# Mixture of experts in 40 units of 128 slots, weights loaded as f32 and cast by VectorE

## The edit

- 40 units of 128 slots stand in for the 23 blocks of 256: eight runs of five units, run r for expert r. Units of an expert beyond five go to free places in other runs.
- The weights of run r+1 are loaded during run r by the SP queue as f32, in 16 pieces of 1 MB, into three staging buffers (`wst`); VectorE casts them to bf16 into the other half of the weight buffers, four pieces in each of the run's first four units. Piece n is asked for when the cast of piece n-3 is done.
- The casts of W2 in DRAM and the last expert's loads at the end of attention are gone. POOL's weight gathers stay for units 1 to 4 of each run, with out-of-bounds indices where the unit belongs to the expert of the unit ahead of it.
- zT, hT, the y accumulators in PSUM and the yb buffers are double for units of 128 slots; a PSUM bank holds four gelu inputs of 128 columns. b1's table is made in five steps. The index calculation is longer.

```diff
 @block.sync
-            e.wait_ge(s_m2, 16 * 22)
+            for r in range(2):
+                e.dma_start(out=b2s[r][:, :], in_=...).then_inc(s_b2r[r], 16)
+            e.wait_ge(s_idx, 1)
+            for r in range(1, NRUN):
+                for k in range(NPC):
+                    n = NPC * (r - 1) + k
+                    if n == 2:
+                        e.wait_ge(s_b1, 5)
+                    if n >= 3:
+                        e.wait_ge(s_cv, n - 2)
+                    src = w1_in if k < 8 else w2_in
+                    r0 = r * 256 + (k % 8) // 4 * 128
+                    e.dma_start(out=wst[n % 3][:, :], in_=src[r0:r0 + 128, k % 4 * 2048:k % 4 * 2048 + 2048]
+                                ).then_inc(s_ws[n % 3], 16)
...
+            e.wait_ge(s_m2, 16 * (NU - CAP))
             (load of x1f)
 @block.gpsimd
-                if it >= 16 and (it - 16) % 5 == 0 and ncast < 56:
-                    e.wait_ge(s_sc, 2 * it + 1)
-                    r0 = 32 * ncast
-                    e.dma_start(out=w2b[r0:r0 + 32, :], in_=w2_in[256 + r0:288 + r0, :], max_dma_last_dim=4096
-                                ).then_inc(s_cw, 16)
-                    ncast += 1
...
-            e.wait_ge(s_pv, NST)
-            end_w2(0)
-            end_w2(1)
-            end_w1(1)
...
+            for u in range(NU):
+                n = u + 1
+                same = n if n < NU and n % CAP else None
+                if u + 5 < NU:
+                    list_gather(u + 5)
+                if u >= 1:
+                    y_scatter(u - 1)
+                    if u % CAP:
+                        b2_gather(u)
+                if same:
+                    w_gather(same, 0)
+                    w_gather(same, 1)
+                if u + 3 < NU:
+                    z_gather(u + 3)
+                if same:
+                    w_gather(same, 2)
+                    w_gather(same, 3)
 @block.tensor
-            for p in range(NPL):
-                h = p % 2
-                e.wait_ge(s_te, 2 * (p + 1))
+            for u in range(NU):
+                h = u // CAP % 2
+                e.wait_ge(s_te, u + 1)
                 for fc in range(16):
+                    n = 16 * u + fc
                     if fc % 8 == 0:
-                        e.wait_ge(s_wf[h][fc // 8], 16 * (p // 2 + 2 - h))
-                    if 16 * p + fc >= 2:
-                        e.wait_ge(s_ge, 16 * p + fc - 1)
+                        loaded(u, fc // 8)
+                    if n >= 8 and n % 4 == 0:
+                        e.wait_ge(s_ge, n - 4)
+                    bk, c0 = 4 + n // 4 % 2, n % 4 * 128
                     for cc in range(8):
                         w0 = (fc // 4) * 4096 + cc * 512 + (fc % 4) * 128
-                        r = e.matmul(PB[4 + fc % 2][:, 0:256], W1s[h][:, w0:w0 + 128],
-                                     zT[h][:, cc * 256:(cc + 1) * 256], start=(cc == 0), stop=(cc == 7))
+                        r = e.matmul(PB[bk][:, c0:c0 + 128], W1s[h][:, w0:w0 + 128],
+                                     zT[u % 2][:, cc * 128:(cc + 1) * 128], start=(cc == 0), stop=(cc == 7))
                     r.then_inc(s_h, 1)
-                if p + 1 < NPL:
-                    turn(p + 1)
-                if p >= 1:
-                    e.wait_ge(s_ye, 4 * p)
+                if u + 1 < NU:
+                    turn(u + 1)
+                if u >= 2:
+                    e.wait_ge(s_ye, 2 * (u - 1))
                 for fc in range(16):
...
-                    for i in range(2):
-                        for hs in range(2):
-                            r = e.matmul(PB[2 * i + hs][:, :], ...)
+                    for hs in range(2):
+                        r = e.matmul(PB[2 * (u % 2) + hs][:, :], hT[u % 2][:, fc * 128:(fc + 1) * 128],
+                                     W2s[h][:, fc * 1024 + hs * 512:fc * 1024 + hs * 512 + 512],
+                                     start=(fc == 0), stop=(fc == 15))
                     r.then_inc(s_m2, 1)
 @block.vector
+            def casts(u):
+
+                run, i = u // CAP + 1, u % CAP
+                if run >= NRUN or i >= 4:
+                    return
+                if i == 0 and run >= 2:
+                    e.wait_ge(s_m2, 16 * CAP * (run - 1))
+                for k in range(4 * i, 4 * i + 4):
+                    n = NPC * (run - 1) + k
+                    dst = W1s[run % 2] if k < 8 else W2s[run % 2]
+                    e.wait_ge(s_ws[n % 3], 16 * (n // 3 + 1))
+                    e.tensor_copy(dst[:, k % 8 * 2048:k % 8 * 2048 + 2048], wst[n % 3][:, :]).then_inc(s_cv, 1)
+
+            for u in range(4):
+                tokens(u)
             turned(0)
+            tokens(4)
             e.wait_ge(s_b1a, 16)
+            for k in range(5):
+                e.tensor_tensor(ap(b1t, 0, [[128, 8], [8, 16], [1, 8]]), ap(oneh, 64 * k, [[8, 8], [0, 16], [1, 8]]),
+                                ap(b1a, 0, [[0, 8], [1, 16], [16, 8]]), ALU.mult)
+                e.drain()
+                e.reduce_sum(b1p[:, 128 * k:128 * (k + 1)], ap(b1t, 0, [[8, 128], [1, 8]]), axis=AX).then_inc(s_b1, 1)
+                e.drain()
+            u_stored(e)
+            for u in range(NU):
+                r, i = u // CAP, u % CAP
+                casts(u)
+                if u + 1 < NU:
+                    turned(u + 1)
+                e.wait_ge(s_b2r[r % 2], 16 * (r // 2 + 1))
+                if i:
+                    e.wait_ge(s_b2g[r % 2], 16 * ((CAP - 1) * (r // 2) + i))
+                e.wait_ge(s_m2, 16 * (u + 1))
+                if u >= 2:
+                    e.wait_ge(s_ad, 16 * (u - 1))
+                for hs in range(2):
+                    e.tensor_tensor(yb[u % 2][:, hs * 512:hs * 512 + 512], PB[2 * (u % 2) + hs][:, :],
+                                    b2s[r % 2][:, hs * 512:(hs + 1) * 512], ALU.add).then_inc(s_ye, 1)
+                e.drain()
+                e.tensor_scalar(yb[u % 2][:, :], yb[u % 2][:, :], lst[:, 16 * u + 1:16 * u + 2], None, ALU.mult
+                                ).then_inc(s_y, 1)
+                if u + 5 < NU:
+                    tokens(u + 5)
```

More of the change, by code:

```diff
@@ L21 @@
 NC4 = 4
-NPL = 23
-BSZ = 256
-TABR = 7 * 2048 + NPL * BSZ
+NRUN = 8
+CAP = 5
+NU = NRUN * CAP
+TABR = E * 2048 + 128
 SPARE = 256
+NPC = 16
 KB = 1024
@@ L252, in build_core_program @@
         tdat = vt("tdat", [128, 128], F32, 174 * KB + 576)
-        xsc = vt("xsc", [128, 640], F32, 131 * KB)
+        xsc = vt("xsc", [128, 1152], F32, 140 * KB)
         W1s = [vt("W1a", [128, 16384], BF16, 0), vt("W1b", [128, 16384], BF16, 64 * KB)]
         W2s = [vt("W2a", [128, 16384], BF16, 32 * KB), vt("W2b", [128, 16384], BF16, 96 * KB)]
-        yb = [vt("yb%d" % i, [128, 2048], F32, (132 + 8 * i) * KB) for i in range(2)]
-        hT = vt("hT", [128, 4096], BF16, 148 * KB)
-        b2s = [vt("b2a", [128, 1024], F32, 156 * KB), vt("b2b", [128, 1024], F32, 160 * KB)]
@@ L261, in build_core_program @@
[L261 to L274, removed]
+        lst = vt("lst", [128, 16 * NU], F32, 128 * KB)
+        yb = [vt("yb%d" % i, [128, 1024], F32, (132 + 4 * i) * KB) for i in range(2)]
+        b1t = vt("b1t", [128, 1024], F32, 140 * KB)
+        b2s = [vt("b2a", [128, 1024], F32, 160 * KB), vt("b2b", [128, 1024], F32, 148 * KB)]
@@ new lines, in build_core_program @@
+        hT = [vt("hT%d" % i, [128, 2048], BF16, (152 + 4 * i) * KB) for i in range(2)]
+        zg = [vt("zg%d" % i, [128, 1024], BF16, (164 + 2 * i) * KB) for i in range(4)]
+        zT = [vt("zTa", [128, 1024], BF16, 172 * KB), vt("zTb", [128, 1024], BF16, 174 * KB)]
+        wst = [vt("wst%d" % i, [128, 2048], F32, k * KB) for i, k in enumerate((194, 176, 140))]
+        b1p = vt("b1p", [128, 16 * NU], F32, 186 * KB)
+        toki = vt("toki", [128, NU], I32, 188 * KB + 512)
+        oneh = vt("oneh", [128, 8 * NU], F32, 188 * KB + 768)
@@ L276, in build_core_program @@
+        idx = vt("idx", [128, 4 * NU], I32, 190 * KB + 64)
+        fst = vt("fst", [128, 16 * 20], F32, 190 * KB + 768)
+        x1f = vt("x1f", [128, 16384], F32, 0)
+        accf = vt("accf", [128, 16384], F32, 64 * KB)
         ident = bfc[:, 0:128]
@@ L326, in build_core_program @@
         s_idx = sem("s_idx")
-        s_wf = [[sem("s_wf%d_%d" % (h, q)) for q in range(4)] for h in range(2)]
-        s_ls, s_lq = [sem("s_ls0"), sem("s_ls1")], [sem("s_lq0"), sem("s_lq1")]
-        s_cw = sem("s_cw")
+        s_w0 = [sem("s_w0_%d" % q) for q in range(4)]
+        s_ws = [sem("s_ws%d" % k) for k in range(3)]
+        s_cv = sem("s_cv")
+        s_wg = [[sem("s_wg%d_%d" % (h, q)) for q in range(4)] for h in range(2)]
+        s_l = [sem("s_l%d" % k) for k in range(4)]
         s_b1a, s_b1 = sem("s_b1a"), sem("s_b1")
@@ new lines, in z_gather, with b2_gather @@
+            def z_gather(u):
+                e.wait_ge(s_li, u + 1)
+                if u >= 4:
+                    e.wait_ge(s_t, u - 3)
+                e.indirect_dma_start(out=zg[u % 4][:, :], out_offset=None, in_=zd,
```

(187 more changed lines are left out.)

159 lines of the change are left out of this document (49 added, 110 removed).

## What the kernel has to compute

```python
# x: [8, 2048, 1024]; 16 heads of 64; 8 experts, two to a token, hidden width 2048
x = x + LN(attn(LN(x)) @ Wo)                  # attn: causal, with a bias slope[h] * (key - 2047)

def ffn(x):                                   # x <- x + LN(ffn(LN(x)))
    z = LN(x) * ln_g + ln_b
    probs = softmax(z @ rW + rb)
    topv, topi = top_k(probs, 2)
    w = mask_of(topi) * topv / sum(topv)      # weight of a token for each expert
    hid = gelu(einsum('bth,ehf->btef', z, W1) + b1)
    outs = einsum('btef,efh->bteh', hid, W2) + b2
    return x + sum(outs * w, over experts)
```

## The kernel as it stood

| | before |
|---|---|
| time, median of 3 runs | 1437.07 us (1435.42 to 1491.76) |
| span of the profiled execution, slowest core | 1436.1 us (eight cores: 1415.2 to 1436.1) |
| PE busy | 1221.8 us, 85% |
| DVE busy | 581.9 us, 41% |
| ACT busy | 604.5 us, 42% |
| POOL busy | 337.1 us, 23% |
| DMA moved | 222.81 MB, mean 155 GB/s |
| of it the software queue (POOL) | 154.84 MB, 60.5% of 16 engines' span |
| of it the hardware queue (SP) | 66.30 MB, 14.0% |
| mean granted clock of TensorE, by core | 0.935 to 0.942 |

### Profiler output for the unedited kernel

One profiled execution on the slowest core, in us unless ns is written; L12 is line 12 of the kernel. 1 busy time (PEld: TensorE's weight loads), 2 busy tenths in 40 slices (PEclk: granted clock), 3 DMA queues, 4 the chain that ended last, 5 costly groups with the idle time before them and its releaser, 6 DMA issues.

```text
span 1436.1 us, 26389 instructions; the slowest of 8 cores (1415.2 to 1436.1 us)
## 1 busy us (share of the span) xinstructions
PE 1221.8 (85%) x8163; PEld 628.1 (44%) x8163; DVE 581.9 (41%) x1319; ACT 604.5 (42%) x1605; POOL 337.1 (23%) x345
## 2 busy tenths in 40 slices
PE   3798999888999999820999999999999989999900
PEld 1333333222332323310666666666666656666500
DVE  4665766675544645443422222121212112222138
ACT  1345566765678778740232223322232222322227
POOL 2000001111011111104443434343434143330200
PEclk9999999999999999965999999999999989999955
DMA  9928556555579999995539528659299942999998
GB/s 206 164 41 147 107 114 143 113 115 104 102 145 171 143 163 164 180 174 172 118 55 265 109 45 185 183 80 272 48 156 227 255 84 45 142 228 233 217 279 309
DMA packets 68034, 222.81 MB, mean 155 GB/s; under 512 B 16528, under 2 KB 19712, under 8 KB 62592
## 3 DMA queue, kind: packets, MB, share of 16 engines
q0 software_dynamic: 48960, 154.84, 60.5%
q1 hardware_dynamic: 18944, 66.30, 14.0%
HBM read 434.72 MB, written 85.97 MB: 363 GB/s over the span
## 4 chain that ended last, share of the span: by engine, by line
PE 75%; DMA 8%; DVE 7%; DVEq 4%; issue 4%; ACT 2%; another core or an unknown queue 1%; POOL 0%; ACTq 0%; SPq 0%; POOLq 0%
PE pb L821 23%; PE pb L834 22%; PE pb L639 8%; PE pb L695 5%; PE pb L722 5%; PE pb L648 4%; PE pb L658 3%; PE pb L727 3%; DMA xt<-x 2%; DVEq L987 2%; PE pb L804 2%; DMA x1d<-xt 1%; DMA xh<-x 1%; ACT slab L880 1%; DVEq L1203 1%
## 5 line engine op out<-in xcount | busy, mean ns | idle before, releaser
L880 ACT ACTIVATE slab<-pb 128x512 bf16<-128x512 f32 (+3 forms) x896 | 316.0, 482 | 183.7 <-PE pb L695 178.7
L968 ACT ACTIVATE hT<-pb,b1p 128x256 bf16<-128x256 f32 x352 | 166.4, 473 | 480.3 <-PE pb L821 466.2
L821 PE MATMUL pb<-zTa,W1a 128*128 128x256 bf16 x1536 | 177.5, 277 | 11.0 <-issue 4.2
L834 PE MATMUL pb<-W2a,hT 128*128 128x512 bf16 x768 | 167.7, 379 | 0.0
L821 PEld LDWEIGHTS pb<-zTa,W1a 128*128 128x128 bf16 x1536 | 141.8, 99 | 47.3 <-issue 14.8
L821 PE MATMUL pb<-zTb,W1b 128*128 128x256 bf16 x1408 | 157.4, 272 | 0.9 <-ACT hT L968 0.4
L834 PE MATMUL pb<-W2b,hT 128*128 128x512 bf16 x704 | 153.7, 379 | 0.0
L821 PEld LDWEIGHTS pb<-zTb,W1b 128*128 128x128 bf16 x1408 | 127.4, 97 | 31.4 <-issue 3.7
L722 PE MATMUL pb<-slab,VS 128*64 128x512 bf16 (+3 forms) x640 | 124.9, 376 | 16.5 <-DVE slab L1155 14.2
L504 POOL DMA_DIRECT2D w2b<-w x56 | 33.0, 590 | 421.5 <-PE pb L695 421.3
L727 PE MATMUL pb<-slab,FS 128*64 128x512 bf16 (+3 forms) x640 | 117.6, 356 | 0.0
(11 more groups left out here) (244 smaller groups left out, 1373.4 us busy)
## 6 DMA issues: line engine op xcount, KB each, us to landing
w2b<-w POOLq DMA_DIRECT2D x56, 512.0 KB
x1f<-x1d SPq DMA_DIRECT2D x4, 2048.0 KB, 34.3
accf<-accd SPq DMA_DIRECT2D x8, 1024.0 KB, 16.7
y<-accf SPq DMA_DIRECT2D x16, 512.0 KB, 8.2
xt<-x SPq DMA_DIRECT2D x15, 512.0 KB, 8.9
x1d<-xt SPq DMA_DIRECT2D x14, 512.0 KB
accd<-at SPq DMA_DIRECT2D x12, 512.0 KB, 9.3
xr<-x SPq DMA_DIRECT2D x10, 512.0 KB, 7.8
```

The lines of the kernel that those rows point to most:

```text
L821: r = e.matmul(PB[4 + fc % 2][:, 0:256], W1s[h][:, w0:w0 + 128], zT[h][:, cc * 256:(cc + 1) * 256], start=(cc == 0), stop=(cc == 7))
L834: r = e.matmul(PB[2 * i + hs][:, :], hT[:, fc * 256 + i * 128:fc * 256 + i * 128 + 128], W2s[h][:, fc * 1024 + hs * 512:fc * 1024 + hs * 5 ...
L880: r = e.activation(slab[it % 4][:, hp * 512 + a0:hp * 512 + a1], PB[2 * (it % 2) + hp][:, a0:a1], AF.Exp, bias=float(bias), scale=0.125)
L968: e.activation(hT[:, fc * 256:(fc + 1) * 256], PB[4 + fc % 2][:, 0:256], AF.Gelu, bias=b1[:, 16 * p + fc:16 * p + fc + 1], scale=1.0).then ...
```

## Timing with the edit

The edit cost 5.5% of the run time.

The changed kernel takes 1516.2 us in the median of 4 runs (1507.37 to 1535.88), the kernel before 1436.24 us beside it. The ratio is 1.055, 95% interval 1.0497 to 1.0604: slower by 5.5%, where 1402 us was forecast.

A forecast was written before the change was run, and what follows sets the result against it. PE was taken to set the time in the expert stage. Sum: 1437 - 63 (PE) - 12 (load wait) + 15 (bias table) + 28 (feeding) - 3 (last scatter) = 1402 us, range 1362 to 1462.

The forecast's parts named there:

- The feeding of weights: Expert stage, weight pieces reaching PE through VectorE's casts: 1 us lost in each of 28 units, 28 us; called the open term.
- The strongest other way: Expert stage: pieces land 3 us later than VectorE can hide, 28 x 3.5 us, kernel near 1472 us; slower given 0.19.
- PE's own time: Expert stage matmuls and turns: 15.3 us a unit, 613 us for 40 units against 676 before, 63 us less.
- The terms at the two ends: Before the stage: 12 us less load wait, about 15 us PE idle for the bias table; at the end: 3 us less.
- The bias table ahead of the first casts: Start of the expert stage: VectorE builds it in five steps before the first casts and second zT; about 15 us of PE idle.
- The end: After the expert stage: a shorter last scatter, 3 us less.

## Looking back

### Why the prediction was wrong

The forecast was 1402 us, faster; measured were 1516.2 us, slower by 5.5%.

**The main cause** is a step that the prediction did not have: its sum has no term for POOL's weight gathers, which it mentions only as traffic beside the weight pieces. With indices out of bounds they move nothing, but they have a completion, and PE waits for it. In the kernel before, the gather for a block went out two blocks ahead, and with blocks of 28.8 us a landing of 18 us cost nothing: none of PE's waits in the stage was for a transfer. In the changed kernel a gather goes out in the unit just ahead, and the unit is half as long: 5.65 us into it, landing 13.7 us later, with PE able to need it at about 14.5. PE waited 122 us for such landings on core 7, and the granted clock fell with the waits of 5 to 6 us: the 128 first matmuls of a unit then took 8.8 to 9.7 us where they take 7.3 at full clock, and the granted clock of the stage was 0.91 after 0.99. With these gathers and their waits left out, and nothing else changed, the kernel took 1422.5 us, 0.9885 of the kernel before. The step from 1.055 to 0.9885 is 6.65% of the time of the kernel before, or 96 us, more than the whole loss of 5.5%. With the same gathers issued one unit earlier, PE's waits for them vanished although they still took 12.1 us to land, and the kernel took 1.0143 of the time of before: 4.1 of the 6.65 points. The other 2.6 points went only with the gathers themselves; beside them VectorE waited 175 us for the gathers of b2, and 115 us without them.

**Why an empty gather takes 13 us** is the new neighbour. The SP queue holds up to three pieces of 1 MB in flight. When the pieces were cut to 64 KB, the rest of the weights not loaded, with every gather and every wait in place, the same gathers landed after 3.4 us on core 0, and PE was busy there for 497.5 of 500 us at full clock.

**The feeding of weights, allowed for with 28 us, was mis-sized.** The prediction said that VectorE takes the pieces in order, that the fourth of a unit is asked for only after the first cast, and that a landing beyond roughly 8 us stops PE, and it allowed 1 us in each of 28 units. That mechanism was the right one. The landing was 11 to 13 us in the median. Without the weight and b2 gathers, making the pieces thin took the kernel from 0.9813 to 0.9244 of the kernel before: 82 us, three times the allowance. The average rate was within the rate that the trace shows (223 against 310 GB/s); a landing time under load isn't read from an average rate. The rate asked for was also a little higher than written: four pieces of 1,024 KB in 15.3 us are 274 GB/s, not 260.

**The strongest other way** named late pieces as what would make the kernel slower. It got the direction, and its price for them, 98 us, is near the 82 measured. It did not get the cause: without the weight and b2 gathers but with the 1 MB pieces the kernel took 1412 us, faster than before.

**PE's own time** was over-estimated. A 128x128 first matmul with its weight load takes 7.31 us / 128 = 57 ns, not 62, and 32 second matmuls take 7.07 us. Where nothing holds PE up, one unit follows the other after 14.5 us (912.55 to 927.05 us in the run without these gathers and with thin pieces), not 15.3, and 40 are 580 us. The gain on PE was there: that run took 1342.8 us.

**The terms at the two ends.** Without the last experts' transfers at the end of attention the first unit began at 670.0 us, after 684.2 on the same core: 14 us sooner, 12 forecast. The bias table ahead of the first casts held PE for 16.8 us, 15 forecast. The end was under-estimated: from the last matmul to the end of the kernel it took 73.8 us on core 7 before and 65.6 after, 8 us less, 3 forecast.

Put together, the run without the weight and b2 gathers took 0.9813 of the kernel before, or 1410 us on its 1437: within 1% of the forecast of 1402, but by luck. Pieces 54 us dearer, PE 33 us cheaper, and 5 us more gained at the end make 16 of the difference, where 8 was measured. The empty gathers make the rest of the way to 1516 us.

### What to carry to other kernels

A transfer that moves nothing still has a landing time, and under load it is that of the queues: list every completion that the bottleneck engine waits for, with its distance from issue to need, and hold that against the landing under the traffic of the new kernel. Cutting the unit of work in half halves every such distance. The order of issue counts too: with the y scatter moved behind the gathers, and no less traffic, the kernel took 3.9% less, as the first weight gather of a unit went out 0.9 us sooner in the mean and landed 1.4 us sooner in the median.

### What the runs showed of the hardware

- A gather with all its indices out of bounds is not free. The page counts 39,984 packets in the software queue with the 128 empty weight gathers and 21,552 without, 144 packets each, for 48.93 against 48.85 MB. The page's figure for HBM reads is no guide to them: it says 756.34 MB with and 219.47 MB without, as if each had read its 4 MB.
- Its landing time depends on what another queue moves: 12.9 us beside 1 MB pieces (core 7), 3.4 us beside 64 KB ones (core 0).
- Short waits cost twice. After a wait of 5.96 us the granted clock was 0.50, the lower of its two levels (1.2 GHz), from 939.7 to 943.0 us, and 0.97 from there to 948.5 us; those 128 matmuls took 9.03 us. After a wait of 0.90 us the clock stayed at 1.00, and 128 took 7.31 us.
- 128-column matmuls, each with a weight load of its own, ran at 57 ns each at a granted clock of 1.00.
